# A two-layer gated attention and feed-forward kernel: first turns, token choice, combination and gelus reordered

**Profiler page.** The page is one execution under the profiler, slowest core; times in us unless marked ns, Lnnn a source line. Parts: engine busy times, 40 slices in busy tenths (PEclk is TensorE's granted clock), DMA queues, the critical chain, the costliest instruction groups (busy, mean ns, idle before and its releaser), DMA issues. The chain is left out here.

```text
span 451.7 us, 10847 instructions
## 1 busy us (share of the span) xinstructions
PE 408.4 (90%) x3690; PEld 295.2 (65%) x3690; DVE 335.8 (74%) x957; ACT 262.0 (58%) x524; POOL 229.5 (51%) x388
## 2 busy tenths in 40 slices
PE   4698999999999999999899999977888879798877
PEld 4345666666666666776478887755666666666666
DVE  3779888888889999883648864544488849879584
ACT  1266777777777777765432223306677767975542
POOL 3455756666666666550200002544588759667521
PEclk8689999999999999998999999969999989988899
DMA  5999999000000000000000000000000000000001
GB/s 169 251 120 124 126 128 113 2 2 2 1 1 2 2 1 2 1 3 0 2 0 1 0 1 1 1 0 1 2 1 2 4 1 1 14 3 14 13 25 35
DMA packets 61285, 13.29 MB, mean 29 GB/s; under 512 B 51489, under 2 KB 60593, under 8 KB 61233
## 3 DMA queue, kind: packets, MB, share of 16 engines
q1 hardware_dynamic: 59776, 11.94, 20.0%
q10 hardware_dynamic: 1328, 0.66, 0.5%
q0 software_dynamic: 128, 0.00, 0.0%
HBM read 11.55 MB, written 1.05 MB: 28 GB/s over the span
## 5 line engine op out<-in xcount | busy, mean ns | idle before, releaser
L395 POOL TENSOR_TENSOR a_rn<-a_ssq,neghalf 128x8 f32<-128x8 f32 x48 | 79.0, 1653 | 25.4 <-DVE a_ssq L961 21.0
L961 DVE TENSOR_REDUCE a_ssq<-q_home 128x8 f32<-128x512 f32 x48 | 32.3, 673 | 9.8 <-ACT q_home L762 9.5
L1690 DVE TENSOR_REDUCE b_mx<-b_s 128x16 f32<-128x1024 f32 x16 | 19.5, 1222 | 23.6 <-PE b_s L1449 23.6
L57 PE MATMUL b_s<-wq_a,ident 128*128 128x256 f32 x106 | 33.0, 460 | 3.8 <-PEq L1191 2.8
L484 PE MATMUL a_x<-wkv_a,a_kvT 128*128 128x512 f32 x64 | 35.2, 632 | 0.5 <-ACT a_kvT L755 0.5
L91 POOL TENSOR_TENSOR moments<-moments,eps_row 128x1 f32<-128x1 f32 x32 | 6.2, 195 | 56.2 <-DVE moments L86 56.2
L768 ACT ACTIVATE kv_home<-a_x,maskcol 128x512 f32<-128x512 f32 x32 | 21.9, 684 | 17.8 <-PE a_x L484 17.8
L1356 POOL TENSOR_TENSOR b_k<-b_ksb,quad 128x256 f32<-128x256 f32 x32 | 19.1, 619 | 21.7 <-ACT b_ksb L1596 21.6
L57 PEld LDWEIGHTS b_s<-wq_a,ident 128*128 128x128 f32 x106 | 23.5, 236 | 7.7 <-issue 3.0
L411 POOL TENSOR_TENSOR a_yr<-a_ymv,eps_row 128x1 f32<-128x1 f32 x16 | 3.1, 192 | 40.6 <-DVE a_ymv L1004 40.6
L980 DVE TENSOR_REDUCE a_mx<-a_s 128x4 f32<-128x512 f32 x32 | 21.9, 685 | 1.6 <-PE a_s L510 1.5
(11 more groups left out here) (288 smaller groups left out, 1208.5 us busy)
## 6 DMA issues: line engine op xcount, KB each, us to landing
w_gu<-in_L_ffn_Wg_dram SPq DMA_DIRECT2D x4, 512.0 KB, 9.4
w_gu<-in_L_ffn_Wu_dram SPq DMA_DIRECT2D x4, 512.0 KB, 11.5
w_d<-in_L_ffn_Wd_dram SPq DMA_DIRECT2D x8, 256.0 KB, 8.3
out_dram<-xs SPq DMA_DIRECT2D x8, 128.0 KB, 1.8
xs<-in_x_dram SPq DMA_DIRECT2D x1, 640.0 KB, 11.3
cs<-in_ctx_dram SPq DMA_DIRECT2D x1, 640.0 KB, 11.4
wkv_a<-in_L_xattn_Wkv_dram SPq DMA_DIRECT2D x1, 512.0 KB, 7.9
nat<-in_L_ffn_w_dram SPq DMA_DIRECT2D x2, 256.0 KB, 3.2
```

The lines of the kernel that those rows point to most:

```text
L57: nc.tensor.matmul(bank, weights, moving, start=True, stop=True)
L395: nc.gpsimd.tensor_tensor(rn[:, tp, i, :], ssq[:, tp, i, :], neghalf[:, 0:H0], ALU.pow)\
L961: nc.vector.tensor_reduce(ssq[:, tp, i, :], sq[:, i, :].rearrange("p (h d) -> p h d", h=H0), AX.X, ALU.add).then_inc(reduced, 1)
L1690: nc.vector.tensor_reduce(mx[:, tp], s4, AX.X, ALU.max).then_inc(maxed, 1)
```

**Timings so far.**

| what | value |
|---|---|
| median of 3 runs (lowest to highest) | 451.96 us (450.45 to 452.37) |
| the profiled execution's own time | 453.46 us |
| its span | 451.7 us, 10847 instructions |
| busy share of the span | PE 90%, PEld 65%, DVE 74%, ACT 58%, POOL 51% |
| first turns, 15 to 30 us | PE busy 10.79 us, granted clock 0.75; DVE 10.85 us |
| turns of the first attention, 60 to 90 us | PE busy 30.00 us; DVE 26.59; ACT 22.32 |
| combination, 273 to 294 us | 1.29 us a tile |
| turns of the second attention, 330 to 360 us | PE busy 26.05 us; DVE 25.06; ACT 22.62 |
| the end, 405 to 452 us | DVE busy 13.53 + 10.31 + 9.49 us of 47 |

**Task.**

```python
x = x + tanh(g_xattn[0]) * perceiver_attention(ctx, layernorm(x), mask)   # 8 heads of 64, l2-normed q and k, layernorm out
x = x + tanh(g_ffn[0])   * moe(layernorm(x))        # 16 experts; each takes its 8 best of 64 tokens of a sequence
x = x + tanh(g_xattn[1]) * attention(layernorm(x), ctx, ctx)              # 16 heads of 8
x = x + tanh(g_ffn[1])   * ternary_ffn(layernorm(x))

# moe: out = scatter_add(topk_w * (gelu(t @ Wg.T) * (t @ Wu.T)) @ Wd.T) + shared expert of the same form
def qlinear(x, w, b):                               # ternary_ffn: layernorm, qlinear, gelu, qlinear
    xq, sx = act_quant(x)                           # round(x * 127 / max|row|), row by row
    wq, sw = weight_quant(w)                        # round(w / mean|w|) clipped to -1, 0, 1
    return xq @ wq.T / (sx * sw) + b
```

**Change tried.** First program: the first two tiles get an order of their own, and the common loop runs from turn 2. An exp table is loaded early on ScalarE. The weights of the first experts are turned in eight halves in turns 8 to 15 instead of whole in turns 12 to 15. In the token choice one shared projection goes behind the logits, an exp table load behind the last copied rows, and indices of the next chunks ahead of gathers. At the end ScalarE loads the exp table.

```diff
-        TURNS = range(NT + 7)
+        TURNS = range(2, NT + 7)
 # gpsimd
             inverse_roots(0)
+            for i in range(3):
+                inverse_norm(0, 0, i)
+            inverse_roots(1)
 # tensor
-            busy(nc, p_s1[:, 0:P], ident[:], ident[:], 12)
+            busy(nc, p_s1[:, 0:P], ident[:], ident[:], 14)
+            xT(0, 0)
+            busy(nc, p_s1[:, 0:P], ident[:], ident[:], 8)
+            xT(1, 1)
+            busy(nc, p_s1[:, 0:P], ident[:], ident[:], 4)
+            project(0, 0, 0)
+            pe.wait_ge(masked_ready, 1)
+            nc.tensor.transpose(p_s0[:, 0:B], mask_rows[:], ident[0:B, 0:B]).then_inc(mask_turned, 1)
+            project(0, 0, 1)
+            project(0, 0, 2)
+            project_v(0, 0, 0)
+            project_v(0, 0, 1)
+            turn_queries(0, 0)
+            turn_keys(0, 0)
+            project(1, 1, 0)
+            project(1, 1, 1)
+            turn_keys(0, 1)
+            project(1, 1, 2)
+            scores(0, 0)
...
             shared_gate(1)
-            shared_up(1)
...
             turn_rows(NT - 1, NT, p_k)
-            pe.wait_ge(xrT_ready, 4)
-            logits(3 * QT, NT - 1)
+            shared_up(1)
             pe.wait_ge(xrT_ready, 5)
-            logits(NT - 1, NT).then_inc(logits_done, 1)
+            logits(3 * QT, NT).then_inc(logits_done, 1)
...
             indices(0)
+            indices(1)
             shared_up(4)
             pe.wait_ge(scT_ready, 2)
             gather(0)
-            indices(1)
             shared_gate(5)
-            shared_up(5)
             gather(1)
             indices(2)
+            indices(3)
+            shared_up(5)
             gather(2)
-            indices(3)
 # scalar
+            affine(0, 0)
+            affine(1, 1)
+            for i in range(3):
+                square(0, 0, i)
+            values(0, 0, 0)
+            values(0, 0, 1)
+            queries_out(0, 0)
+            keys_out(0, 0, 0)
+            square(1, 1, 0)
+            square(1, 1, 1)
+            keys_out(0, 0, 1)
+            square(1, 1, 2)
...
-            nc.scalar.activation(table[:], neghalf[:, 0:1], ACT.Exp)
             rows_out(NT - 1, NT, 5, p_k)
+            nc.scalar.activation(table[:, 0:1], neghalf[:, 0:1], ACT.Exp)
             act.wait_ge(l_shifted, 1)
             nc.scalar.activation(ex[:], ex[:], ACT.Exp).then_inc(l_exp_done, 1)
 # vector
+            dve.wait_ge(norms_ready, 1)
+            normalise(0, 0)
+            normalise(1, 1)
+            find_masked()
+            replace_masked(0, 0)
+            key_weights()
+            replace_masked(1, 1)
+            reduce(0, 0, 0)
+            dve.wait_ge(second_in, 16 * 2)
+            row_sums(GROUPS[1][0], GROUPS[1][0] + 2)
+            reduce(0, 0, 1)
+            scale(0, 0, 0)
+            reduce(0, 0, 2)
+            last = row_sums(GROUPS[1][0] + 2, GROUPS[1][1])
+            scale(0, 0, 1)
+            group_moments(1, last)
+            scale(0, 0, 2)
...
-                if NT - 4 <= s < NT:
+                if NT - 8 <= s < NT:
                     dve.wait_ge(w_in, 16 * 16)
-                    turn_expert(nc, weights, s - (NT - 4))
+                    turn_expert(nc, weights, (s - (NT - 8)) // 2, (s % 2,))
```

```diff
 # tensor
-            busy(nc, p_s[:, 0, 0:256], ident[:], v["wq_a"][:, 0:256], 7)
+            for s in range(NT + 1):
+                if exists(s, NT):
+                    turn_outputs(s, s % 2)
+                if exists(s - 1, NT):
+                    add_up(s - 1, (s - 1) % 2)
+                if s in (2, 4):
+                    turn_context(s // 2 - 1)
+                if s in (6, 9):
+                    turn_input(s // 3 - 2, s // 3 - 2)
+                if s == 8:
+                    project(0, 0)
+                if s in (10, 12):
+                    turn_ternary(s // 2 - 5)
...
-            for s in range(NT + 12):
-                if s >= NT + 2:
-                    wait(pe, shifted, NT)
-                    busy(nc, p_s[:, 0, 0:256], ident[:], v["wq_a"][:, 0:256], 3)
+            for s in range(1, NT + 4 + NP):
...
-                if exists(s - 11, NT):
-                    turn_hidden(s - 11)
+                if exists(s - NT - 4, NP):
+                    down(s - NT - 4)
+                if exists(s - NT - 3, NP):
+                    turn_hidden(s - NT - 3)
...
+            def turn_hidden(j):
+                if j < 2:
+                    pe.wait_ge(shifted, NT)
+                wait(pe, gT_ready, j - 1)
+                busy(nc, p_s[:, 2 * (j % 2), 0:256], ident[:], v["wq_a"][:, 0:256], 2)
+                pe.wait_ge(g_rounded, 2 * j + 2)
+                for i in range(2):
+                    for c in range(C):
+                        last = nc.tensor.transpose(p_s[:, 2 * (j % 2) + i, c * P:(c + 1) * P],
+                                                   hid[:, 2 * j + i, c * P:(c + 1) * P], ident[:])
                 last.then_inc(gT_done, 1)
 # scalar
-                for first, end in GROUPS:
-                    if s - 7 == end - 1:
-                        for t in range(first, end):
-                            gelu(t)
...
                 if exists(s - 2, NT):
                     exp(s - 2, s % 2)
+                if s == NT + 1:
+                    gelu(0)
+                if s >= NT + 2 and exists(s - NT, NP):
+                    gelu(s - NT)
...
+                if s == NT + 1:
+                    gelu(1)
+                if exists(s - NT - 2, NP):
+                    hidden_out(s - NT - 2)
 # vector
-                if exists(s - 9, NT):
-                    hidden_largest(s - 9)
...
-                if exists(s - 9, NT):
-                    hidden_factors(s - 9)
...
-                if exists(s - 9, NT):
-                    hidden_round(s - 9)
+                if exists(s - NT - 1, NP):
+                    hidden_largest(s - NT - 1)
...
+                if exists(s - NT - 2, NP):
+                    hidden_round(2 * (s - NT - 2))
+                if exists(s - NT - 1, NP):
+                    hidden_bound(s - NT - 1)
...
+                if exists(s - NT - 2, NP):
+                    hidden_round(2 * (s - NT - 2) + 1)
+                if exists(s - NT - 1, NP):
+                    hidden_factor(s - NT - 1)
...
+                if exists(s - NT - 4, NP):
+                    final(s - NT - 4)
```

More of the change, by code:

```diff
@@ L302, in first_half @@
         wsum = sb("wsum", [P, 2])
-        table = sb("table", [P, 1])
+        table = sb("table", [P, 2])
         hg = wkv_a[:].rearrange("p (i k) -> p i k", i=2)
@@ L1064, in _ @@
             token_numbers()
+            dve.wait_ge(norms_ready, 1)
[15 more added lines that the diff above has]
+            scale(0, 0, 2)
+            later = sum(GROUPS[2]) // 2
             for s in TURNS:
@@ L1172, in _, with turn_expert @@
                     turn_expert(nc, weights, e + 3)
-def turn_expert(nc, v, e):
+def turn_expert(nc, v, e, layers=(0, 1)):
     w_gu, w_d, w_T, w_turned = (v[n] for n in "w_gu w_d w_T w_turned".split())
     ep = e % 4
-    for i in range(2):
+    for i in range(2) if 0 in layers else ():
         nc.vector.transpose(w_T[:, ep, 2 * i:2 * i + 2, :].rearrange("p i k -> p (i k)"),
                             w_gu[:, i, e].rearrange("p k c -> p (k c)")).then_inc(w_turned, 1)
-    for i in range(2):
+    for i in range(2) if 1 in layers else ():
@@ L1183, in turn_expert @@
         nc.vector.transpose(w_T[:, ep, 4 + i, :], w_d[:, i, e].rearrange("p k c -> p (k c)")).then_inc(w_turned, 1)
[L1186 to L1257, removed]
@@ L1284, in sem @@
             return ph.enter_context(nc.semaphore("b_" + name))
+        turned = sb("turned", [P, 2, 3, P])
         xn = sb("xn", [P, 2, D])
@@ L1336, in attention_ffn @@
             sem(n) for n in ("tern_chain", "tern_ready", "tern_turned", "tern_out"))
+        turn_done, turn_ready, sum_done, x_summed, rooted = (
+            sem(n) for n in ("turn_done", "turn_ready", "sum_done", "x_summed", "rooted"))
+        sum_stats, sum_moments, sum_root = next_norm(nc, v, ph, "c")
         @block.sync
@@ L1383, in norm_back, with add_bias_2, hidden_back @@
                 nc.gpsimd.tensor_tensor(back_[:, 0, t % 4], top[:, 0, t % 4], wback[:, 0:1], ALU.mult).then_inc(h_back, 1)
-            def hidden_back(t):
-                pool.wait_ge(g_bound, t + 1)
-                wait(pool, x_done, t - 3)
-                nc.gpsimd.tensor_tensor(back_[:, 1, t % 4], top[:, 1, t % 4], wback[:, 1:2], ALU.mult).then_inc(g_back, 1)
-            def add_bias_2(t, tp):
-                pool.wait_ge(x_new, t + 1)
-                wait(pool, x_done, t - 1)
-                nc.gpsimd.tensor_tensor(xb2[:, tp, :], xs[:, t, :], rows[:, 3, :], ALU.add).then_inc(xb2_ready, 1)
+            def add_bias_2(j):
+                pool.wait_ge(x_new, 2 * j + 2)
+                pool.wait_ge(mv_ready, 2 * j + 2)
+                r = slice(2 * j, 2 * j + 2)
```

(152 more changed lines are left out.)

127 lines of the change are left out of this document (46 added, 81 removed).

**Forecast.** TensorE's order of work and its waits were taken to set the time in all four places; -5 - 2.5 - 8 - 12 + 4.5 = -23 takes 452 to 429 us, range 421 to 438.

**Outcome.** Faster: a run takes 4.6% less time than it did.

The kernel after takes 431.24 us, median of 4 runs (429.39 to 432.88), the kernel before beside it 451.2 us. The ratio is 0.9541, with a 95% interval of 0.9503 to 0.9578: 4.6% faster. The profiled execution has a span of 428.9 us, before 451.7.

The account below looks back on a forecast made before the run.

Parts of the forecast that it names:

- First turns: Start of the first attention: first scores at 24 us instead of 29.19, powers directly following the squares; -5 us.
- Token choice: Path to the logits loses the 1.28 us exp table load and one shared projection; indices go ahead of the gather; -2.5 us.
- Combination: Second attention's first stages move between sixteen combination tiles: 9.8 us go, about 2 us of TensorE work added; -8 us.
- The exp table loaded beforehand: Before the second attention, named under the combination term: exp table already loaded, with no size of its own.
- Turns of the second attention: Fifteen turns take 103.5 us, undisturbed 90.3; with every gelu behind the last exp, -12 us.
- The end: Last scores to end: 46 us instead of 41.7; some 11 us more VectorE work, about 14 us idle there; +4.5 us.
- The rival of the clock: In the tail: TensorE, with fewer fillers, drops to its lower clock, another 6 us, towards 455 us; slower given 0.03.
- The other part of the rival: In the tail: gelu pairs serialise ScalarE, VectorE and TensorE at 6 us instead of 3.5, adding 20 us; slower given 0.03.

**Why the prediction was right in the total, and which terms were off.**

The prediction said 429 us, and 431.24 was measured. It had the direction of each of its five terms, but two sizes were well off, and they cancelled. That the total came so close is luck.

- **What made the kernel faster.** The main cause of the outcome is that waits went at two places that are not paid for elsewhere: 11.5 us in the first program and 9.9 us between the start of the combination and the first row maxima of the second attention, with a share of TensorE's clock in both that is told below. The third gain, 13.7 us in the turns of the second attention, is nearly given back by the 12.3 us that the end grew by. The sum is -22.8 us of span. With the first program alone put back as before, the kernel took 445.2 us, 13.9 us more; with the first stages of the second attention alone put behind the combination, 437.5 us, 6.2 us more.
- **First turns, forecast -5.** 5.8 measured: the first scores came at 23.36 us (forecast 24, before 29.19). The reason given holds for 3.6 us of it: GpSimd's powers start that much earlier, since the sums of squares no longer stand behind the next group's moments. The other 2.2 us lie behind the powers, where TensorE was partly at its lower clock before (granted 0.77 up to the first scores) and is not now (1.00). The prediction did not name the clock here, and no run separates it. The turns between gave 1.3 us that were not in the sum.
- **Token choice, forecast -2.5.** From the last normalised row to the combination 4.3 us went, 0.9 of it ahead of the logits' maxima. The table load did leave the way of the last copy; the shared projection did not leave the path to the logits, it now fills TensorE's wait for that copy. And the clock was 0.93 around the token choice before and 1.00 after. At an equal clock of 0.86 the old first program took 70.3 us for this stretch and the new one 68.4, so the order is worth about 1.9 us and part of the rest is clock.
- **Combination, forecast -8.** 9.9 measured. Some 6 us of it is overlap, as the run with these stages behind the last combination tile showed; the rest is left for the boundary between two programs, the filler matmuls behind it and the lower clock there.
- **The exp table loaded beforehand.** The prediction counted it among the reasons and gave it no price of its own. With the old first program, which does not load it, the combination and the start of the second attention took the same 24.3 us, and the turns 0.5 us more: it is worth at most that.
- **Turns of the second attention, forecast -12.** 13.7 measured. The reason given was gelus and table changes in front of the exps. With eight gelus put back between the exps alone the kernel took 445.0 us and the sixteen row maxima spanned 105.4 us instead of 90.3; with plain copies in the same places 434.7 us and 92.5 us. So it is mainly the table changes, four loads of 1.28 us, and TensorE's fall to its lower clock behind them (granted 0.74 in a stretch of 26 us there, 1.00 with the copies), and hardly ScalarE's time. The Trainium skill, "ScalarE: Activation LUTs", section "Table sets: the hidden batching unit", says to batch activations by table set, not by function. The trace agrees: with all gelus behind the last exp the maxima spanned 90.3 us. The same page of the Trainium skill, section "What ACT_TABLE_LOAD costs", gives 1283 ns for the load and about 1380 ns for a drain. The load is 1.28 us here too, but the gelu started 1.31 us after the end of the instruction ahead of the load, so no such drain is to be seen; the measurement decides.
- **The end, forecast +4.5: the step that failed in size.** The prediction said that the added work on the hidden rows, 11 us on VectorE, would mostly fill VectorE's idle 14 us. It took 53.6 us from the last scores to the end instead of 41.7, +11.9. VectorE was busy 31.8 us of 49.3 and TensorE 32.4, so neither was full: a sum of busy time was compared with idle time where a chain of dependent steps sets the pace. Two things lengthen that chain. First, in the steady part a pair took 3.53 us, because down projection, fillers, transposes and ScalarE's copy stood one behind another. With the transposes of the next pair put ahead of the down projection, the order that the kernel before had, a pair took 3.11 us, the end 6.3 us less in the trace, and the kernel 426.8 us, 4.5 us less. Second, TensorE was at its lower clock for about 20 us, and four rows of the chain took 7.4 us there instead of 3.6.
- **The rival of the clock.** The prediction named TensorE's lower clock at the end as a danger worth 6 us, as part of a slower kernel. The clock did fall, to a mean of 0.56 of full speed over 23 us, near its 1.2 GHz level, and by the four rows it cost about 3.8 us, an estimate; this part of the rival came true. Four fillers in each of five turns brought it to 0.94, and the kernel took 432.7 us, no less. But 7.0 us of these fillers stood on the chain of waits themselves. So fillers are not the way to win this time here, and what the clock alone costs stays open. The other part of the rival, 6 us a pair, did not come: a steady pair took 3.53 us.

In the spans, the first program gave 4.0 us more than forecast and the two middle stages 3.6 more together; the end took 7 to 8 us more. So the stages sum to -22.8 us, where -23 was forecast. The medians differ by 20.0 us only, because the profiled execution of the kernel before was slower than its median and that of the kernel after a little faster; that is the 2 us by which the total was off.

**What to carry to other kernels.**

Split the span at landmarks that both kernels have, since a small miss in the total can hide two large ones. Work that moves behind a pipelined loop is priced by its dependence chain for each tile, with TensorE's part at the clock that it will have there, and not by the idle time of its busiest engine; put the next tile's producer ahead of this tile's consumer, so that the copy between them is hidden. Fillers that keep the clock up help only where they do not stand on the chain. A table change between exps can cost twice its load or more when TensorE waits for the exp.

**What was not expected of the hardware.**

Four table loads of 1.28 us, 5.1 us in sum, lengthened the turns by 12.9 us in the traces and the kernel by 10.3 us in the medians, since TensorE ran partly at its lower clock in the turns behind them: the granted clock over 26 us was 0.74, against 1.00 with copies in place of the gelus.

In six traces with the same first program the combination started between 260.84 and 264.55 us. That scatter is the clock: in four of them the granted clock from 195 to 220 us was 1.00 and the combination started by 261.57 us; in the other two it was 0.86, and the stretch from the last normalised row to the combination took 68.4 us instead of 65.0. Apart from that the stretches repeat closely: from the first gather to the combination it took 53.7 us in all six, and 55.5 and 55.6 us in the two traces of the old first program. So before a small difference between two landmarks is put down to an order of work, the granted clocks of the two stretches have to be compared.
